# An audio tower on one core: w1 loaded once and recast, four experts' gates past memory, token products in quarter tiles

## What was changed

- x of all pairs is loaded straight into `x_in`; the DVE re-laying (X) is gone. T g.0 turns each block with plain products against the identity, one for each sequence, into the upper and the lower 64 partitions of the bank.
- T g.1 to T g.3 of pairs 1 to 3 use four 64 x 64 tiles in place of two 128 x 128 products; sequence and token half swap places between partitions and banks at each stage, and the convolution reads accordingly.
- w1 comes once, 65 rows with b1 as the last, ahead of x of pairs 2 and 3. PE multiplies it by a `recast` matrix made on POOL (S0.10 to S0.13, four banks of 512 columns; S0.14 for the gate), ACT copies it to w1_s.
- The search uses VectorE's `max` and `max_index` on each of six blocks of 16, then two comparisons with the expert's number.
- The first four experts of pair 0 (XE) get their gated input without memory: DVE multiplies xa by the gate with tokens in partitions (`xe`), PE turns it, ACT copies it to xg (steps E0.0 to E0.3).
- The filter's taps and zeros are written to memory from ACT's queue, and its tanh table is loaded early by a dummy tanh.
- The plans are reordered: T2.5, A1.0, T3.5 and A1.1 now stand on PE between A0.9 and A0.12; the bias turning S0.8 ahead of T0.1; SP stores pair 1's output ahead of handing on pair 3's gates.

```diff
-ROWS_AT = 3
-ROW = 768
+ROWS_AT = 4
+XE = 4
+ROW = 751
...
             "tensor": """
-                T0.0 T0.1 T1.0 S0.8 S0.1 T0.2 S0.2 T2.0 T0.3 T0.4 T1.1 T2.1 T1.2 T0.5 T2.2 T1.3 T3.0 T1.4 T2.3 A0.0
-                T3.1 A0.1 T2.4 A0.2 T1.5 A0.3 T3.2 A0.4 A0.5 T3.3 T2.5 T3.4 A0.8 A0.9 A1.0 A1.1 A0.12 A1.2 T3.5
-                A1.3 A1.4 in0.0 A1.5 in0.1 out0.0 in0.2 out0.1 in0.3 out0.2 in0.4 out0.3 in0.5 b0.0 in0.6 out0.4
+                T0.0 S0.8 T0.1 T0.2 T1.0 T0.3 S0.1 T0.4 S0.2 T1.1 S0.10 T0.5 T1.2 S0.11 T2.0 T3.0 S0.12 T1.3 T2.1
+                S0.13 S0.14 T3.1 A0.0 T1.4 A0.1 T2.2 A0.2 T3.2 A0.3 T1.5 A0.4 T2.3 A0.5 T3.3 T2.4 T3.4 A0.8 A0.9
+                T2.5 A1.0 T3.5 A1.1 A0.12 E0.0 A1.2 in0.0 E0.1 A1.3 in0.1 E0.2 A1.4 E0.3 in0.2 A1.5 out0.0 in0.3
+                out0.1 in0.4 out0.2 in0.5 out0.3 in0.6 b0.0 in0.7 out0.4 in0.8 A1.8 out0.5 in0.9 A1.9 out0.6 in0.10
...
             "vector": """
-                X0.0 T0.0 X1.0 T1.0 S0.8 S0.1 X2.0 T0.2 X3.0 S0.2 T2.0 T0.4 S0.5 T1.2 T0.6 T0.7 T2.2 T3.0 T0.8 T1.4
-                S0.6 T2.4 A0.2 A0.3 T1.6 T3.2 A0.5 T1.7 A0.6 A0.7 T3.4 T1.8 A0.9 T2.6 A0.10 A0.11 T2.7 A1.2 T2.8
-                A1.3 T3.6 gate0.0 gate0.1 gate0.2 gate0.3 A1.5 T3.7 gate0.4 gate0.5 A1.6 gate0.6 gate0.7 gate0.8
+                T0.0 S0.6 T0.2 S0.8 S0.5 T1.0 S0.1 T0.4 S0.2 T0.6 T1.2 T0.7 T2.0 T3.0 T0.8 S0.14 T1.4 A0.2 A0.3
+                T2.2 T3.2 T1.6 A0.5 T1.7 A0.6 T2.4 T3.4 A0.7 T1.8 A0.9 A0.10 A0.11 E0.0 T2.6 E0.1 A1.2 T2.7 E0.2
+                A1.3 E0.3 T2.8 gate0.4 gate0.5 T3.6 gate0.6 A1.5 gate0.7 T3.7 A1.6 gate0.8 gate0.9 gate0.10 A1.7
...
@@ sync
+                        if g == 0 and e1 <= XE:
+                            continue
...
+            load_x(sp, 0, 0, (0, SPLIT, TOK))
+            sp.wait_ge(zeroed, 1)
             for b in range(PAIR):
+                sp.dma_start(w_tok[b * D:(b + 1) * D, 0:2, b * D:(b + 1) * D],
+                             w_in.rearrange("n d m -> d n m")).then_inc(ld_in, 16)
+            for b in range(PAIR):
+                load_x(sp, 1, b, (0, SPLIT, TOK))
...
+            sp.dma_start(w1_raw[0:D, :].rearrange("h (e f) -> h e f", e=E), w1.rearrange("e h f -> h e f")).then_inc(ld_w1, 16)
+            sp.dma_start(w1_raw[D:D + 1, :].rearrange("h (e f) -> h e f", e=E), b1.unsqueeze(0)).then_inc(ld_w1, 16)
+            sp.dma_start(gate_raw[0:D, :], gate_w).then_inc(ld_gate, 16)
+            sp.dma_start(gate_raw[D:D + 1, :], gate_b.unsqueeze(0)).then_inc(ld_gate, 16)
             for g in (2, 3):
                 for b in range(PAIR):
-                    load_x(sp, g, b, (0, TOK))
-            sp.wait_ge(blanked, 3)
...
-                sp.dma_start(w1_s[at], w1[:, 0:DX, :].rearrange("e h f -> h e f")).then_inc(ld_w1, 16)
-                sp.dma_start(w1_s[last], b1.unsqueeze(0)).then_inc(ld_w1, 16)
-                sp.dma_start(w1_last[at], w1[:, DX, :].partition_broadcast(DX)).then_inc(ld_w1, 16)
+                    load_x(sp, g, b)
@@ scalar
+            act.dma_start(filt_pad[0:1, MID:MID + TAPS], filt.unsqueeze(0)).then_inc(ld_filt, 16)
+            act.wait_ge(filt_zero, 1)
+            act.dma_start(filt_pad[0:1, 0:MID], filt_row[:, 0:MID]).then_inc(ld_filt, 16)
+            act.dma_start(filt_pad[0:1, MID + TAPS:ROW], filt_row[:, 0:ROW - MID - TAPS]).then_inc(ld_filt, 16)
...
+            act.activation(scratch[:, 1:2], scratch[:, 0:1], ACT.Tanh).then_inc(warm, 1)
+            act.wait_ge(ld_filt, 48)
+            act.dma_start(band[:, 0:BANDW], shifts).then_inc(ld_band, 16)
...
+                    act.copy(w1_s[:, PIECE * k:PIECE * (k + 1), :].rearrange("p e f -> p (e f)"),
+                             (a0, a1)[k % 2][:]).then_inc(w1_ready, 1)
+            def early(_, e):
+                act.wait_ge(xe_turned, e + 1)
+                act.copy(xg[:, e], y[e % 2][:, 0:TO]).then_inc(xe_ready, 1)
@@ vector
-                    pick_a(link, logits, first)
-                    pick_b(link, pick1[:])
+                    for j in range(NJ):
+                        ins = nc.vector.max(out=best8[:, j, :], in_=logits[:, j, :])
+                    link(ins)
+                    nc.vector.tensor_tensor(top[:, 2, :], best8[:, :, 1], best8[:, :, 0], ALU.subtract).then_inc(diff_ready.sem, 1)
                 elif s == 10:
...
+                    for j in range(NJ):
+                        ins = nc.vector.max_index(out=best_at[:, j, :], in_max=best8[:, j, :], in_values=logits[:, j, :])
+                    link(ins)
+                    every = number[:].broadcast_to([TOK, NJ, E])
+                    nc.vector.tensor_tensor(pick1[:], every, wide(best_at[:, :, 0], E), ALU.is_equal)
+                    link(nc.vector.tensor_tensor(pick2[:], every, wide(best_at[:, :, 1], E), ALU.is_equal))
...
+            def early(g, e):
+                dve.wait_ge(gates_made.sem, 1)
+                if e >= 2:
+                    dve.wait_ge(xe_turned, e - 1)
+                nc.vector.tensor_tensor(xe[e % 2][:], xa[:], gates[:, :, e:e + 1].broadcast_to([TOK, NJ, D]),
+                                        ALU.mult).then_inc(xe_made, 1)
@@ tensor
+                    k = s - 10
+                    if k == 0:
+                        pe.wait_ge(ld_w1, 16 * 2)
...
+                    mm((a0, a1)[k % 2][:], recast[:].rearrange("p b d -> p (b d)"),
+                       w1_raw[:, PIECE * F * k:PIECE * F * (k + 1)], start=True, stop=True).then_inc(w1_cast, 1)
+            def early(g, e):
...
+                for r in range(NR):
+                    ins = nc.tensor.transpose(y[e % 2][:, r * TOK:(r + 1) * TOK],
+                                              xe[e % 2][:, PAIR * r:PAIR * (r + 1)].rearrange("p b d -> p (b d)"),
+                                              ident[0:TOK, 0:TOK])
...
+                    pe.wait_ge(x_in_ready[g], 32 * PAIR)
                     for c in range(NT):
-                        ins = nc.tensor.transpose(banks[c // NR][:, c % NR * TOK:(c % NR + 1) * TOK],
-                                                  x_in[g][:, c].rearrange("p b d -> p (b d)"), ident[0:TOK, 0:TOK])
+                        for b in range(PAIR):
+                            ins = mm(banks[c // NR][b * D:(b + 1) * D, c % NR * TOK:(c % NR + 1) * TOK],
+                                     x_in[g][:, b, c, :], ident[0:TOK, 0:TOK], start=True, stop=True)
...
+                    if g:
+                        pe.wait_ge(ready.sem, ready.after(g, 2))
+                        for c in range(2):
+                            for r in range(2):
+                                rows = slice(r * D, (r + 1) * D)
+                                ins = mm(banks[r][c * D:(c + 1) * D, 0:HT], w_tok[rows, (0, 1, 3)[s - 1], rows],
+                                         src[g][rows, halves[c]], start=True, stop=True)
+                                if c:
+                                    ins.then_inc(said.sem, 1)
+                        return
...
-                pe.wait_ge(xg_ready.sem, n + 1)
+                if n < XE:
+                    pe.wait_ge(xe_ready, n + 1)
+                else:
+                    pe.wait_ge(xg_ready.sem, n + 1 - XE)
```

More of the change, by code:

```diff
@@ L66, in signal @@
             return Signal(sem(name), per, unit)
+        MID = 368
+        BANDW = MID + TAPS // 2 + 2 * TOK + 1
+        assert BANDW + TOK <= ROW and MID + TAPS // 2 >= 3 * TOK
         ident = sb("ident", [P, P])
@@ L135, in audio_tower @@
         xg = sb("xg", [P, XG, TO])
+        xe = [sb(f"xe{i}", [TOK, NJ, D]) for i in range(2)]
         hid = sb("hid", [F, HID, PAIR, TO])
@@ L174, in audio_tower @@
         zeroed = sem("zeroed")
[L175 removed]
+        filt_zero = sem("filt_zero")
+        warm = sem("warm")
+        gate_blank = sem("gate_blank")
+        recast_ready = sem("recast_ready")
+        w1_cast = sem("w1_cast")
+        gate_cast = sem("gate_cast")
+        gate_ready = sem("gate_ready")
+        xe_made = sem("xe_made")
+        xe_turned = sem("xe_turned")
+        xe_ready = sem("xe_ready")
         b2_blank = sem("b2_blank")
@@ L332, in stage_a @@
                                     .then_inc(gate_rows_in.sem, 16)
-                        if g:
-                            sp.wait_ge(xg_ready.sem, xg_ready.after(g - 1, e1))
+                        if g == 0 and e1 <= XE:
+                            continue
+                        if g > 1 or g and e1 > XE:
+                            sp.wait_ge(xg_ready.sem, xg_ready.after(g - 1, e1) - XE)
                         for b in range(PAIR):
@@ L765, in gate @@
                     k = CHUNKS.index(e)
-                    dve.wait_ge(gate_all_ready[k].sem, gate_all_ready[k].after(g, PAIR))
-                if e == 0:
+                    dve.wait_ge(gate_all_ready[k].sem, gate_all_ready[k].after(g - (e < XE), PAIR))
+                if n == XE or g and e == 0:
                     dve.wait_ge(xat_ready.sem, xat_ready.after(g, 1))
@@ L796, in setup @@
```

(28 more changed lines are left out.)

210 lines of the change are left out of this document (91 added, 119 removed).

## The program it belongs to

```python
# token stage
for i in range(2): out = tanh(out @ W_in[i] + b_in[i])
out = abs(core_diag) * out * out
for i in (1, 0):   out = tanh(out @ W_out[i] + b_out[i])
h = conv1d(out, filter of 15 taps, stride 2, padding 7)      # 8 x 375 x 64
# attention, causal, relu instead of softmax, divided by max(row, 1)
n = layernorm(h); h = h + (relu(causal(n Wq^T (n Wk^T)^T)) / max(row, 1)) (n Wv^T) Wo^T
# 16 experts, the best two of each token, on n = layernorm(h)
logits = n @ gate_w + gate_b;  two best -> softmax weights
moe = sum over the two of  weight * (relu(n @ w1[e] + b1[e]) @ w2[e] + b2[e])
h = h + layernorm(n + moe) * gamma + beta
```

## Where the time went without the edit

| | |
|---|---|
| median of 3 runs | 193.9 us (193.89 to 196.59) |
| profiled execution | 194.28 us, span 192.1 us |
| PE busy | 162.3 us (85%) |
| DVE, ACT, POOL busy | 112.5, 90.3, 37.7 us |
| experts' products L934, L947 | 58.8 and 59.1 us, 512 instructions each |
| read from memory, written | 17.32 MB, 0.96 MB |

### Its profile

One profiled execution on the slowest core, in us unless ns is written; L12 is line 12 of the kernel. 1 busy time (PEld: TensorE's weight loads), 2 busy tenths in 40 slices (PEclk: granted clock), 3 DMA queues, 4 the chain that ended last, 5 costly groups with the idle time before them and its releaser, 6 DMA issues.

```text
span 192.1 us, 3827 instructions
## 1 busy us (share of the span) xinstructions
PE 162.3 (85%) x1474; PEld 92.4 (48%) x1474; DVE 112.5 (59%) x283; ACT 90.3 (47%) x158; POOL 37.7 (20%) x52
## 2 busy tenths in 40 slices
PE   0789599998852989999998999999999988999810
PEld 0455367685731845443455353453754435455410
DVE  0644556638697268867249987467698345572141
ACT  0223356546323137655545636547365662666410
POOL 6553001154331102400002510003032001120030
PEclk9999999999995599999999999999999999999995
DMA  5229445830000279600269720369500589420001
GB/s 157 58 76 206 99 73 136 134 75 2 3 0 0 68 203 243 148 0 3 52 198 235 181 45 7 101 195 246 118 0 13 105 241 247 102 45 0 0 3 40
DMA packets 18781, 18.54 MB, mean 97 GB/s; under 512 B 8898, under 2 KB 15084, under 8 KB 18761
## 3 DMA queue, kind: packets, MB, share of 16 engines
q1 hardware_dynamic: 17778, 17.58, 37.6%
q0 software_dynamic: 272, 0.39, 1.4%
q10 hardware_dynamic: 713, 0.32, 0.6%
HBM read 17.32 MB, written 0.96 MB: 95 GB/s over the span
## 4 chain that ended last, share of the span: by engine, by line
PE 43%; SPq 14%; DMA 13%; issue 13%; POOL 7%; DVE 5%; ACT 1%; POOLq 1%; DVEq 0%; ACTq 0%
PE y L947 14%; PE z L934 14%; DMA w_last<-in_L_ffn_w_dram 6%; SPq L369 5%; SPq L365 3%; PE a L867 3%; SPq L336 3%; DMA out_dram<-y_out 3%; POOL w_s L526 3%; PE z L835 2%; PE a L876 2%; DMA gate_all<-gates_dram 2%; DMA filt_row<-n_L_tok_conv_filter_dram 2%; PE z L913 2%; PE a L897 2%
## 5 line engine op out<-in xcount | busy, mean ns | idle before, releaser
L468 ACT ACTIVATE hid<-z 128x750 f32<-128x750 f32 x64 | 50.7, 796 | 36.7 <-PE z L934 36.3
L947 PE MATMUL y<-hid,w_s 64*64 64x375 f32 x512 | 59.1, 483 | 0.3 <-ACT hid L468 0.3
L934 PE MATMUL z<-xg,w_s 64*64 64x375 f32 x512 | 58.8, 477 | 0.0
L771 DVE TENSOR_TENSOR xg<-xa_t,gate_all 128x375 f32<-128x375 f32 x64 | 35.8, 584 | 19.8 <-PE z L934 11.0
L934 PEld LDWEIGHTS z<-xg,w_s 64*64 64x64 f32 x512 | 22.5, 132 | 19.1 <-issue 15.5
L947 PEld LDWEIGHTS y<-hid,w_s 64*64 64x64 f32 x512 | 19.9, 131 | 19.5 <-ACT hid L468 9.4
L530 POOL TENSOR_TENSOR stat_A<-stat_A,minus_half 125x6 f32<-125x6 f32 x4 | 5.8, 1460 | 51.6 <-DVE stat_A L592 51.5
L530 POOL TENSOR_TENSOR stat_F<-stat_F,minus_half 125x6 f32<-125x6 f32 x4 | 6.0, 1503 | 41.4 <-DVE stat_F L592 41.4
L695 DVE SCALAR_TENSOR_TENSOR attn<-a,causal_cap 125x125 f32<-125x125 f32 (+1 forms) x16 | 5.3, 351 | 13.0 <-PE a L867 12.5
L530 POOL TENSOR_TENSOR stat_T<-stat_T,minus_half 125x6 f32<-125x6 f32 x4 | 5.7, 1431 | 36.4 <-DVE stat_T L592 36.4
L637 DVE COPY x_in<-x_raw 125x384 f32<-125x384 f32 x8 | 4.0, 546 | 10.6 <-DMA x_raw<-in_x_dram 10.6
(11 more groups left out here) (138 smaller groups left out, 201.8 us busy)
## 6 DMA issues: line engine op xcount, KB each, us to landing
gate_all<-gates_dram SPq DMA_DIRECT2D x56, 187.5 KB, 4.2
gate_all<-gates_dram SPq DMA_DIRECT2D x16, 93.8 KB, 2.8
w_s<-in_L_ffn_w_dram SPq DMA_DIRECT2D x2, 504.0 KB
w_last<-in_L_ffn_w_dram SPq DMA_DIRECT2D x2, 504.0 KB
x_raw<-in_x_dram SPq DMA_DIRECT2D x4, 187.5 KB
out_dram<-y_out SPq DMA_DIRECT2D x8, 93.8 KB
w_s<-in_L_ffn_w_dram SPq DMA_DIRECT2D x1, 512.0 KB, 11.0
x_raw<-in_x_dram SPq DMA_DIRECT2D x3, 168.0 KB
```

What stands on the lines that cost most here:

```text
L468: act.activation(hid[:, n % HID], z_pair[e % 2][:, :, 0:TO], ACT.Relu).then_inc(hid_ready.sem, 1)
L771: nc.vector.tensor_tensor(xg[:, n % XG], xa_t[g % 2][:], gate_all[:, e], ALU.mult).then_inc(xg_ready.sem, 1)
L934: ins = mm(z[e % 2][b][q, 0:TO], w1_s[f, e, q], xg[f, n % XG], start=True, stop=True)
L947: ins = mm(y[h][b * D:(b + 1) * D, 0:TO], w2_s[q, e, :], hid[q, (E * g + e) % HID, b], start=e == 0, stop=e == E - 1)
```

## Timing with the edit

The edit saved 3.8% of the run time.

The changed kernel took 187.04 us, median of 4 runs (186.39 to 188.85), beside 194.55 us for the kernel before on the same chip: a ratio of 0.962 (95% interval 0.956 to 0.969). Forecast was 186.5. On a second chip, where the kernel before took 192.71, it took 188.09 (187.02 to 189.38): 0.974 (0.969 to 0.979). So the gain is about 3 to 4%, and the spread of 2.5 us within one kernel is part of what has to be explained.

A forecast was written before the change was run, and what follows sets the result against it. PE was taken as the bound: once the experts run, only less PE work or an earlier start counts. Terms summed to -6.4, with -1.0 more at the start -7.4: 186.5 us by the median, range 182.4 to 190.6.

The forecast's parts named there:

- Tiles: Token stages T1 to T3 of pairs 1 to 3: nine sets at 0.75 instead of 1.27 us, -4.7 us.
- x turned: Turning x as loaded on PE, 1.5 us a pair, with the re-laying on DVE gone: together +1.3 us.
- Rival A: Turning x does not overlap: 2.5 instead of 1.5 us on three pairs, +5.5, so 192.0; chance 0.08.
- The start, -1.0 more: Pair 0's x no longer shares the queue, T0.1 no longer precedes the bias turning: up to -1.5, taken as -1.0.
- VectorE's hold-up: PE's wait at 24.48 for a DVE copy, held by re-laying pair 3's x, goes: -2.6 us.
- Filter, 0: Filter moves to ScalarE's queue, three short transfers landing at about 7, before the first tanh due at 9.6: nothing.
- Casts: Recasting w1 on PE: four products of 0.87 us and a gate product of 0.3, +3.8 us; ScalarE's copies cost nothing.
- Gates' wait: PE's 3.9 us wait for the gates goes, as two convolutions and two short steps now stand before their turning: -3.9.
- The low clock, -3.0: The low clock behind the gates' wait goes: 2.25 us on pair 3's convolution and half of L867's 1.62, -3.0.
- Waits at A0.8: T2.4 and T3.4 ahead of A0.8, their bias sums ahead of xa on DVE: +1.0 us, between 0 and 2.
- Search: DVE's search for the experts takes 3.1 to 5.0 us instead of 5.8, off the path either way.
- Rival B: w1 lands late, PE stops at the first cast: small slip 189 to 190.5, chance 0.10; a large one 0.05.

The follow-up runs named there:

- The idle work: The changed kernel with the third and fourth cast made a second time behind T3.4, nothing moved: 188.48 us, 0.976 of the kernel before.

## Looking back

### Why the prediction came out

The forecast 186.5 with a first expert at 59 to 61 was met on the first chip (187.04, 60.18); on the second the gain is smaller (a ratio of 0.974 where 0.962 was forecast) and the first expert of the profile stands at 62.78. The mechanism was right: PE is the bound, and the experts could start 11 us earlier. But several steps were off, in both directions.

*Tiles.* Right. Steps of 0.68 to 0.79 a set (one of 0.96), most of them 0.79, against 0.75 taken; undoing it showed 2.95 of 3.8 us arriving at A0.8.

*x turned.* Right: steps of 1.33 and 1.38 against 1.5, T0.2 at 10.89 against 11.0. Rival A is out. The rule of the Trainium skill ("TensorE: Matmul & The Clock Gate", The mechanism), by which the loads of the same rows stand outside, would have given 1.3 us more per pair; these rows speak against it for products in two column halves.

*The start, -1.0 more.* This did not come. T0.2 was to be at 11.0 before that term and stands at 10.89, and the first product starts at 4.49, where x had come at 4.46 before.

*VectorE's hold-up.* Right in kind: the 2.56 us went, and with the laying put back waits of 0.48, 1.43 and 1.31 us for VectorE's copies came. The 5.9 us by which the first expert moved there is no measure of the -2.6: x lands later there than in the kernel before, and the clock fell twice.

*Filter, 0.* Half right. ScalarE's first tanh was not late for it, but the term looked only at the short transfers. The read back with the shift, issued at 5.92, landed 11.6 us later, and VectorE, in whose queue its copy now stands ahead of T1.0, stood for it:

```profile
17.57 0.63 DVE L643 COPY conv_w<-band 125x125 f32<-125x125 f32 x4 [2.87 <-DMA band<-filt_pad]
```

PE's 0.55 us for wo_t, whose copy stands behind it, follow from this. In the other profiles this wait of VectorE is 0 to 3.3 us; why it differs so is open.

*Casts.* Mis-sized: steps of 0.96 to 1.06, not 0.87, so 4.3 us with the gate product instead of 3.8. The price by columns was right for a cast among full-size products (0.86 with the full tiles put back). What it left out is the change of form: the prediction let the first set of quarter tiles after another form cost more, but not the casts beside such sets, about 0.1 us for each such neighbour. ScalarE's copies took 584 ns, little less than estimated from the earlier trace rows, and were free.

*Gates' wait.* Right. No PE wait there, and none with the old search either (in two profiles with the clock fallen), so it is the new order that covers the search; that order was not undone by itself. Without the bypass PE waited three times, for about 1 us each. Rival C is out: PE did not wait ahead of in0.4.

*The low clock, -3.0.* Half right, and by the runs' mean granted clock (0.963 to 0.980 in seven of eight, 0.988 in the profiled one) the step that failed in most of them. "Granted clock 1.00 in all of it" held in the profiled run, and that the run without a fall was the profiled one is chance. In the second profile the lower level is back, from 50 us instead of 57, and costs 2.6 us. The prediction tied the fall to PE's wait of 3.9 us and took the wait and the fall away together. The trace of the kernel before already spoke against that (PE's timeline, then stretches as in the earlier trace rows):

```profile
56.14 0.90 PE L855 MATMUL a<-xn_t,w_qk 128*128 128x375 f32 x2 [0.56 <-ACT xn_t L425]
60.90 0.44 PE L902 MATMUL a<-ident,gates 125*96 125x125 f32 x1 [3.86 <-DVE gates L735]
```
```profile
56.00:57.00 1.00, 0.86 (x2) 0.30 (x2) 0.93 (x3) 0.09 (x1) 0.00 (x0) 1.00 0.00 0
57.00:58.00 1.00, 0.04 (x1) 0.00 (x0) 0.93 (x4) 0.79 (x2) 0.00 (x0) 0.67 0.00 0
```

The wait begins at 57.04, and a mean of 0.67 between 57 and 58 puts the fall at about 57.3: PE had stood for 0.3 us of the 3.9, so the wait as a whole is not what brought it. Ahead of it lies the stretch around A0.8 and A0.9 with its gaps (from 53.01 on there), and it is in or behind this stretch that the clock falls again in the second profile. The idle work showed besides that filling the wait of 2.19 us does not keep the clock.

*Waits at A0.8.* The size was near (2.19 where 0.8 + 1.0 was taken), the reason wrong: not the bias sums but GpSimd's root, as xa made first showed. A wait of 0.93 ahead of E0.0, for ScalarE's copy of pair 3's convolution, was not in the sum, nor were 1.1 us for wo's load and 0.6 for wo_t.

*Search.* Priced at 0, worth 1.3 us or more. It is off the path to the first expert, as argued. The step that failed is "nothing but PE work counts" once the experts run: later searches stand between VectorE, ScalarE's queue and PE, and their length is seen as waits of 0.69 to 1.95 us.

*w1's landing.* Right: no wait at the first cast, needed at 21.07, there by 19.48 at the latest. Rival B is out, rival D too.

So -7.9 by the profiled executions against -7.4 forecast is a sum whose errors nearly cancel, and that it comes so near is luck. Up to the first expert, less the 3.7 us moved behind it, it is 60.18 + 3.7 - 71.12 = -7.2. By PE's two timelines from T0.2 on, this has three parts. T0.2 comes 2.0 us earlier, where 2.9 was taken. PE's waits fall by 4.7 (from 10.4 in all to 5.6), where the terms make 5.5: A0.8, E0.0 and wo cost more than taken, but waits of 0.56, 0.44 and 0.94 us in pair 1's steps, between 56 and 70 us of the kernel before, went as well and were not counted. PE's work falls by 0.5, where the terms make 1.0 more: the casts are 0.5 dearer, but the nine sets save 5.0 instead of 4.7, T0.2 itself is 0.6 shorter (2.15 instead of 2.79), and the rest is spread over small steps that I did not follow. Behind the first expert 124.1 - 3.7 = 120.4 stands against 121.0; that -0.6 was priced at nothing.

### What to carry to other kernels

When a wait is named, follow it one step further back before filling or removing it: the sums in front of xa were hidden in GpSimd's root, and moving them brought the first expert 1.2 us later. Work that one engine can do at any time belongs in that engine's own wait, not where its input is first there: two casts, moved 17 us back into PE's wait, brought the first expert 2.2 us forward without any work being cut. A gain that is priced as "the clock will not fall" should be kept apart in the sum, with its own chance; and before a fall is put down to a wait, the granted clock should be read in stretches short enough to show which of the two began first.
